# A graph network on Trainium2: row buffers of the first attention sweep, three in place of five

## The chip, the cores and the metric

The kernel runs on one core of one Trainium2 chip. The metric is the device time of one execution in microseconds, lower is better.

## The reference

Four graph layers are added to a stream of node features, one after the other: 12,500 nodes with 128 features, 200,000 edges sorted by their destination. Cut to what matters, with `h` for the activated layernorm of `x` ahead of each layer:

```python
# L0: graph attention, one head (L1 is alike, with four heads and edge terms in the logit)
xw    = h @ W                                            # (12500, 128)
logit = leaky_relu((xw*att_src).sum(-1)[src] + (xw*att_dst).sum(-1)[dst], 0.2)
w     = exp(logit - segment_max(logit, dst)[dst])
out   = segment_sum(w * xw[src], dst) / segment_sum(w, dst)
x     = x + relu(batchnorm(out + bias))
# L2: MLP over [h, segment_sum(edge_attr_128, dst), u]
# L3: relational convolution: sums of (h @ W_type)[src] over dst, by edge type
```

The changed part is the first pass over the edges: for each edge the row `xw[src]` and its logit are fetched, and the weighted rows are summed within each run of edges with the same destination. The same pass also sums `edge_attr_128` by destination, which L2 needs later.

## The kernel before

The edges lie in 128 strands, one for each partition. A group is 16 edges of each strand; there are 98 groups (`NG`), and a sweep over the edges goes through them in order. Three sweeps follow each other, with node work between them: the first attention sweep (L0, the function `attention_edges` with `attr` given), the second (L1, the same function without `attr`) and the relational sweep (L3).

In an attention sweep each engine runs its own program, written out by hand, and semaphores join them. GpSimd (POOL, `gpsimd`) issues 16 indirect DMAs per group (L1111), each of which gathers one table row for each of the 128 partitions into a row buffer. The row buffers are `rows`, `NS` of them, used in turn: group g lies in buffer g % NS. A row is 258 floats wide in the first sweep: 130 gathered, 128 of edge attributes. SyncE (SP, `sync`) loads the edge attributes into the same buffer (L1134), two groups ahead, then the 13 edge features for the second sweep into a double buffer (L1138), and stores each finished group to memory (L1125). ScalarE computes the exponentials. VectorE (`vector`) does the rest for each group: z (L1257, the first instruction that needs the gathered rows), running maxima (L1261 to L1273), the attribute part (L1202 and L1210, twice each), the product of the edge features (L1284, L1296), the weighting (L1290), and the joins that carry the sums from column to column (L1225, L1228, twice each). The second L1228 of a group is the last work on its buffer before the store; it raises `edges_summed`. Group 97, the last one, is done in two halves, with its attribute part ahead of both.

The gathers of group g wait for two things, from g = NS on:

```python
e.wait_ge(*stored[s].at(16 * (g // NS)))   # the store of group g-NS has landed
e.wait_ge(*summed.at(g - NS + 2))          # group g-NS+1 is joined
```

The load of the attributes (`load`) waits for the same store and for the attribute part of group g-NS+1.

After the sweep the border crossing carries sums that go on from one strand to the next. Its work tiles (`decay`, `states`, `xs`, `head`, made by `spare`) lie in row buffers, and wait until these are stored.

Of the kernel before, what the change touches and what calls it, by code (L numbers as in the profile page):

```python
# [15 lines left out]
P = 128  # L16
D = 128
GC = 16
GK = 8
# [46 lines left out]
def build(nc, io, n_nodes, n_edges):  # L66
# [17 lines left out]
    class Layer:  # L84
        def __init__(self, name, heads, edge_terms, beside=0):
            self.name = name
            self.H, self.C = heads, D // heads
            self.NW = heads * (self.C + 1)
            self.M0 = self.NW
            self.A0 = self.NW + heads  # L90
            self.AE = heads if edge_terms else 0
            self.W = self.A0 + self.AE
            self.WN = self.NW + self.AE
            self.WS = self.W + beside
            self.table = dram(f"table_{name}", [NP, self.W])
            self.sums = dram(f"sums_{name}", [EP + NV + 1, self.WS])
            self.dst_logit = dram(f"dst_logit_{name}", [EP + NP, heads])
            self.node_logit = dram(f"node_logit_{name}", [NP, heads])
# [19 lines left out]
    def sem_of(kind, total):  # L118

        if kind not in shared:  # L120
            shared[kind] = [ctx.enter_context(nc.semaphore(kind)), 0]
        signal = Signal(*shared[kind])
        shared[kind][1] += total
        return signal

    def turns(n, depth, slot):

        return (n - slot + depth - 1) // depth

    def buffers(where):  # L130
        def sb(name, shape, dt=F32):
            n_buffers[0] += 1
            return where.enter_context(nc.sbuf_tensor(f"{name}_{n_buffers[0]}", list(shape), dt))
        return sb
# [73 lines left out]
    class Gathers:  # L208


        def __init__(self, NS):
            self.NS = NS
            self.first_half = sem_of("edges_first_half", 16 * GK)
            self.slot = [sem_of(f"edges_gathered{i}", self.total(max(g for g in range(NG) if g % NS == i)))
                         for i in range(NS)]

        def total(self, g):
            return 16 * GC * (g // self.NS + 1) - (16 * GK if g == NG - 1 else 0)

        def landed(self, g, i):  # L220
            return self.first_half if g == NG - 1 and i < GK else self.slot[g % self.NS]

# [829 lines left out]
    def attention_edges(L, sb, dst_l, edge_logit, first, attr=None, feat_dram=None, proj=None):  # L1052

        H, C, NW, M0 = L.H, L.C, L.NW, L.M0
        NS = 6 if attr is None else 5
        last = (NG - 1) % NS
        rows = sb("edge_rows", [P, NS, GC, L.WS])
        z = sb("z", [P, 2, GS, GK, H])
# [12 lines left out]

        def spare(i):

            s = (NG - NS + i) % NS
            return rows[:, s, :, :].rearrange("p k w -> p (k w)"), [stored[s].at(16 * turns(NG, NS, s))]

        (decay, decay_free), (states, states_free), (xs, xs_free), (head, head_free) = [spare(i) for i in (0, 1, 2, NS - 2)]
        free = {"state": states_free, "state2": states_free, "decay": decay_free, "xs": xs_free, "head": head_free}
        heads_of_strands = head[:, 0:GK * L.WS].rearrange("p (k w) -> p k w", k=GK)
        tail = rows[:, last, GC - GK:GC, :]  # L1080
# [1108 lines left out]
    with ctx:  # L2189
# [3 lines left out]
        with ExitStack() as local:  # L2193
            sb = buffers(local)
            dst_l = sb("dst_logit", [P, EC, A.H])
            proj = sb("edge_proj", [P, B.H, EF])
            first_a = Expand(A, sb, dst_l, scattered_a)
            expand_a = expand_a_stage(first_a, proj, sb("w_edge", [P, EF, B.H, B.C]), sb("att_edge", [P, B.H, B.C]))
            edges_a = attention_edges(A, sb, dst_l, edge_logit, first_a, io["ea128"], io["ea13"], proj)
        with ExitStack() as local:  # L2200
            nodes_a = nodes_a_stage(local)
        with ExitStack() as local:
            sb = buffers(local)
            dst_l = sb("dst_logit", [P, EC, B.H])
            first_b = Expand(B, sb, dst_l, scattered_b)
            expand_b = expand_b_stage(first_b, edge_logit)
            edges_b = attention_edges(B, sb, dst_l, edge_logit, first_b)
# [168 lines left out]
```

## Time and profile before

| | |
|---|---|
| time, median of 3 runs (lowest, highest) | 7913.09 us (7904.06, 7922.76) |
| the profiled execution: its own time | 7910.48 us |
| its span (first to last recorded instruction) | 7898.4 us |
| first sweep, from 326.3 us to 2576 us of the span | 2249.7 us |
| second sweep, 2942 to 5120 | 2178 us |
| relational sweep, 5567 to 7740 | 2173 us |
| POOL busy | 5330.2 us (67%) |
| VectorE busy | 3624.6 us (46%) |

The stages follow each other: no work of a later sweep stands in an earlier one, so a microsecond in a sweep is one of the total. The rest of the span, outside the three sweeps, is the preparation of the graph and the node stages.

### The profile page before, as it was taken

The numbers are of one execution on the slowest core, as the hardware profiler recorded it, in microseconds if no ns is written. First come the engines' busy times: TensorE is split into PE (matmuls) and PEld (weight loads), VectorE is DVE, ScalarE is ACT, GpSimd is POOL, SyncE is SP. The second block draws the span as 40 slices with busy tenths as digits, with TensorE's granted clock in tenths as the row PEclk, the third lists the DMA queues.
The fourth block names the chain that finished last, engine by engine and source line by source line (L and its number), as shares of the span: only waits on it lengthen the run. The fifth ranks groups of instructions, "written<-read, shape, count | busy, mean of one in ns | idle before, by whom it ended". The sixth has DMA issues, their size and how long they took to land. (4 is left out here: it accounts for less than half of the span.)

```text
span 7898.4 us, 20407 instructions
## 1 busy us (share of the span) xinstructions
PE 641.1 (8%) x2458; PEld 427.8 (5%) x2458; DVE 3624.6 (46%) x6297; ACT 534.5 (7%) x1434; POOL 5330.2 (67%) x5327
## 2 busy tenths in 40 slices
PE   1100000000000430000000000069200000000000
PEld 1100000000000430000000000034100000000000
DVE  6556666756666565443334433467222222222223
ACT  1100000000000120000000000058000000000000
POOL 5676667666764557777777777721677777777776
PEclk7555555555555665555555555579555555555555
DMA  5356566656665423333333333345333332233232
GB/s 172 117 177 193 179 198 198 198 177 197 199 203 169 152 93 113 107 98 104 104 103 104 101 101 104 101 154 211 124 97 95 95 95 95 90 95 95 94 95 90
DMA packets 324460, 1042.91 MB, mean 132 GB/s; under 512 B 101449, under 2 KB 117964, under 8 KB 286434
## 3 DMA queue, kind: packets, MB, share of 16 engines
q0 software_dynamic: 175072, 371.37, 18.5%
q1 hardware_dynamic: 92914, 452.26, 16.7%
q10 hardware_dynamic: 56336, 217.99, 7.2%
q14 instruction: 119, 0.97, 0.0%
q8 instruction: 19, 0.31, 0.0%
HBM read 527.27 MB, written 513.96 MB: 132 GB/s over the span
## 5 line engine op out<-in xcount | busy, mean ns | idle before, releaser
L2051 POOL DMA_INDIRECT edge_rows<-table_rel,rel_row x1568 | 1601.6, 1021 | 674.5 <-issue 566.2
L1111 POOL DMA_INDIRECT edge_rows<-table_b,src_i x1568 | 1642.4, 1047 | 525.5 <-issue 524.4
L1111 POOL DMA_INDIRECT edge_rows<-table_a,src_i x1568 | 1482.4, 945 | 706.4 <-issue 480.5
L2134 DVE TENSOR_TENSOR edge_rows<-edge_rows,ps 128x1024 f32<-128x1024 f32 x195 | 238.0, 1221 | 1650.4 <-DMA edge_rows<-table_rel,rel_row 1647.1
L1257 DVE TENSOR_TENSOR z<-edge_rows,dst_logit 128x16 f32<-128x16 f32 (+2 forms) x198 | 40.5, 204 | 1177.0 <-DMA edge_rows<-table_b,src_i 1145.1
L1228 DVE TENSOR_TENSOR edge_rows<-edge_rows,ps 128x1032 f32<-128x1032 f32 (+1 forms) x390 | 484.0, 1241 | 190.7 <-remote 142.7
L1225 DVE TENSOR_TENSOR ps<-edge_rows,ps 128x1032 f32<-128x1032 f32 (+1 forms) x390 | 485.6, 1245 | 53.5 <-DVE edge_rows L1228 42.9
L1290 DVE TENSOR_TENSOR edge_rows<-edge_rows,ps 128x2064 f32<-128x2064 f32 (+2 forms) x198 | 456.4, 2305 | 92.6 <-issue 70.2
L1169 ACT ACTIVATE ps<-weight_decay 128x32 f32<-128x32 f32 (+2 forms) x198 | 47.6, 240 | 4105.0 <-issue 2154.1
L844 PE MATMUL ps<-ident,edge_rows 128*128 128x128 f32 x16 | 3.9, 426 | 3907.9 <-DVE edge_rows L1210 2233.3
L1210 DVE TENSOR_TENSOR edge_rows<-edge_rows,ps 128x1024 f32<-128x1024 f32 x195 | 236.8, 1215 | 89.6 <-remote 84.6
L1202 DVE TENSOR_TENSOR ps<-edge_rows,ps 128x1024 f32<-128x1024 f32 x195 | 238.9, 1225 | 59.6 <-DVE edge_rows L1273 59.6
L2120 DVE TENSOR_TENSOR ps<-edge_rows,ps 128x1024 f32<-128x1024 f32 x195 | 239.5, 1228 | 36.0 <-DMA edge_rows<-table_rel,rel_row 29.4
L1327 POOL DMA_INDIRECT node_sums<-sums_b,sum_row x98 | 95.4, 974 | 230.6 <-DVE out_b L1433 169.5
L844 PEld LDWEIGHTS ps<-ident,edge_rows 128*128 128x128 f32 x16 | 3.1, 223 | 3908.5 <-issue 2233.5
L1968 PE MATMUL ps<-w_rel,own_part 128*128 128x512 f32 x392 | 184.3, 607 | 10.5 <-DVE rel L1883 8.9
L949 PE MATMUL ps<-ident,edge_rows 128*1 128x128 f32 (+1 forms) x16 | 3.7, 414 | 2204.8 <-DVE edge_rows L1228 2204.8
L2081 ACT ACTIVATE ps<-keep 128x16 f32<-128x16 f32 x98 | 19.6, 201 | 2111.8 <-issue 1823.0
L1273 DVE TENSOR_TENSOR edge_rows<-weight_decay,z 128x8 f32<-128x8 f32 (+1 forms) x392 | 71.6, 183 | 190.7 <-remote 122.5
L1529 POOL DMA_INDIRECT dst_logit_b<-node_logit_b,start_row x98 | 99.0, 1011 | 83.6 <-DVE node_logit_b L393 55.0
L524 POOL DMA_INDIRECT dst_logit_a<-node_logit_a,start_row x98 | 98.0, 1000 | 79.3 <-ACT node_logit_a L376 44.2
L1327 POOL DMA_INDIRECT node_sums<-sums_a,sum_row x98 | 94.9, 969 | 81.6 <-issue 38.1
(284 smaller groups left out, 2921.8 us busy)
## 6 DMA issues: line engine op xcount, KB each, us to landing
sums_a<-edge_rows SPq DMA_DIRECT2D x98, 2064.0 KB
sums_b<-edge_rows ACTq DMA_DIRECT2D x98, 1120.0 KB
edge_rows<-in_ea SPq DMA_DIRECT2D x98, 1024.0 KB
sums_rel<-edge_rows ACTq DMA_DIRECT2D x98, 1024.0 KB
table_rel<-rel SPq DMA_DIRECT2D x98, 512.0 KB
edge_rows<-table_a,src_i POOLq DMA_INDIRECT x1568
edge_rows<-table_b,src_i POOLq DMA_INDIRECT x1568
edge_rows<-table_rel,rel_row POOLq DMA_INDIRECT x1568
```

The source lines that it names most:

```text
L1111: e.indirect_dma_start(out=rows[:, s, i, 0:L.W], out_offset=None, in_=L.table, in_offset=bass.IndirectOffsetOnAxis(ap=src[:, at:at + 1], a ...
L1202: attr_step.append(then(e.tensor_tensor(old_attr, before(g, t)[:, :, L.W:L.WS], bc(keep_now[:, t, :].unsqueeze(2), [P, GK, D]), ALU.mult)))
L1210: done = e.tensor_tensor(now, now, old_attr, ALU.add)
L1225: done = then(e.tensor_tensor(heads(old), heads(before(g, t)), bc(decay_now.unsqueeze(3), [P, GK, H, C + 1]), ALU.mult))
L1228: done = e.tensor_tensor(now, now, old, ALU.add)
L1290: t_weight = then(e.tensor_tensor(now, now, bc(weights.unsqueeze(3), [P, (end - first) * GK, H, C + 1]), ALU.mult))
L1327: e.indirect_dma_start(out=self.buf[:, k % self.depth, b, :], out_offset=None, in_=self.sums, in_offset=bass.IndirectOffsetOnAxis(ap=sum_r ...
L1529: e.indirect_dma_start(out=B.dst_logit, out_offset=bass.IndirectOffsetOnAxis(ap=start_row[:, j:j + 1], axis=0), in_=node_b[:, j, :], in_of ...
L1968: done = e.matmul(ps[:, 4 + 2 * (j % 2) + h, 0:half * D], own_part[:, j, :], w_rel[:, h * half:(h + 1) * half, :].rearrange("p r d -> p (r ...
L2051: e.indirect_dma_start(out=rows[:, s, i, :], out_offset=None, in_=table_rel, in_offset=bass.IndirectOffsetOnAxis(ap=rel_row[:, at:at + 1], ...
L2120: e.tensor_tensor(old, before, keep_now, ALU.mult).then_inc(step.sem, 1)
L2134: i = e.tensor_tensor(steps(g)[:, t, :, :], steps(g)[:, t, :, :], old, ALU.add)
```

## The change

The first sweep (`attr` given) has three row buffers instead of five. The tiles of the border crossing no longer lie in row buffers but have memory of their own, four tiles of 8 x 258 + 64 floats for each partition, and no wait for a store goes with them. The second sweep keeps its six buffers: its head tile was number NS - 2 = 4 and is 4 now.

```diff
@@ -1052,7 +1052,7 @@
     def attention_edges(L, sb, dst_l, edge_logit, first, attr=None, feat_dram=None, proj=None):
 
         H, C, NW, M0 = L.H, L.C, L.NW, L.M0
-        NS = 6 if attr is None else 5
+        NS = 6 if attr is None else 3
         last = (NG - 1) % NS
         rows = sb("edge_rows", [P, NS, GC, L.WS])
         z = sb("z", [P, 2, GS, GK, H])
@@ -1071,10 +1071,12 @@
 
         def spare(i):
 
+            if attr is not None:
+                return sb(f"border_work{i}", [P, GK * L.WS + 64])[:, :], []
             s = (NG - NS + i) % NS
             return rows[:, s, :, :].rearrange("p k w -> p (k w)"), [stored[s].at(16 * turns(NG, NS, s))]
 
-        (decay, decay_free), (states, states_free), (xs, xs_free), (head, head_free) = [spare(i) for i in (0, 1, 2, NS - 2)]
+        (decay, decay_free), (states, states_free), (xs, xs_free), (head, head_free) = [spare(i) for i in (0, 1, 2, 4)]
```

From L1074 on the changed kernel's lines are numbered two higher. No instruction of the sweep comes or goes; what moves is what instructions wait for.

On POOL, at the start of the first sweep, before. A row is one kind of DMA in program order, with how many follow each other and, in brackets, the semaphores that it waits for (`edges_summed`: joined groups, `edges_stored0`, 1, ...: the store of that buffer):

```order
L1111 DMA edge_rows<-table_a,src_i 128x130 [waits stage_done]
L1111 DMA edge_rows<-table_a,src_i 128x130 x8
L732 DMA first_logit<-node_logit_a,dst_first 128x1
L1111 DMA edge_rows<-table_a,src_i 128x130 x71
L1111 DMA edge_rows<-table_a,src_i 128x130 [waits edges_summed,edges_stored0]
L1111 DMA edge_rows<-table_a,src_i 128x130 x15
L1111 DMA edge_rows<-table_a,src_i 128x130 [waits edges_summed,edges_stored1]
```

The same place of the changed kernel:

```order
L1113 DMA edge_rows<-table_a,src_i 128x130 [waits stage_done]
L1113 DMA edge_rows<-table_a,src_i 128x130 x8
L732 DMA first_logit<-node_logit_a,dst_first 128x1
L1113 DMA edge_rows<-table_a,src_i 128x130 x39
L1113 DMA edge_rows<-table_a,src_i 128x130 [waits edges_summed,edges_stored0]
L1113 DMA edge_rows<-table_a,src_i 128x130 x15
L1113 DMA edge_rows<-table_a,src_i 128x130 [waits edges_summed,edges_stored1]
```

The first gather that waits stood after 80 others, at the sixth group, and stands after 48 now, at the fourth; from there each group's first gather waits, and the stores that it waits for come round in threes.

On SP (SyncE), at the start of the first sweep, before:

```order
L1138 DMA feats<-in_ea 128x208 [waits feats_used]
L1125 DMA sums_a<-edge_rows 128x2x2064 [waits edges_summed,attr_summed]
L1134 DMA edge_rows<-in_ea 128x16x128
L1138 DMA feats<-in_ea 128x208 [waits feats_used]
L1125 DMA sums_a<-edge_rows 128x2x2064 [waits edges_summed,attr_summed]
L1134 DMA edge_rows<-in_ea 128x16x128
L1138 DMA feats<-in_ea 128x208 [waits feats_used]
L1125 DMA sums_a<-edge_rows 128x2x2064 [waits edges_summed,attr_summed]
L1134 DMA edge_rows<-in_ea 128x16x128 [waits attr_summed,edges_stored0]
```

The same place of the changed kernel:

```order
L1140 DMA feats<-in_ea 128x208 [waits feats_used]
L1127 DMA sums_a<-edge_rows 128x2x2064 [waits edges_summed,attr_summed]
L1136 DMA edge_rows<-in_ea 128x16x128 [waits attr_summed,edges_stored0]
L1140 DMA feats<-in_ea 128x208 [waits feats_used]
L1127 DMA sums_a<-edge_rows 128x2x2064 [waits edges_summed,attr_summed]
L1136 DMA edge_rows<-in_ea 128x16x128 [waits attr_summed,edges_stored1]
```

The order of loads and stores is the same. The load of the attributes behind the first store (group 3 of the sweep, counted from 0) waited for nothing, since its buffer was new; now it waits for that very store to land and for the attribute part of the group in work.

## Rows read from the trace of the kernel before

**Rows 1.** The page: busy time by engine; POOL in 40 equal slices, in tenths.

```profile
PE 641.1 (8%) x2458; PEld 427.8 (5%) x2458; DVE 3624.6 (46%) x6297; ACT 534.5 (7%) x1434; POOL 5330.2 (67%) x5327
...
POOL 5676667666764557777777777721677777777776
```

**Rows 2.** Windows by stage, three sweeps: length, busy (count) by engine, PEclk, DMA, GB/s.

```profile
326.30:2576.00 2249.70, 7.50 (x34) 5.09 (x35) 1462.89 (x1979) 42.08 (x200) 1487.02 (x1572) 0.50 0.61 190
...
2942.00:5120.00 2178.00, 1.86 (x8) 0.88 (x8) 898.41 (x1295) 45.99 (x198) 1643.38 (x1569) 0.50 0.36 105
...
5567.00:7740.00 2173.00, 52.62 (x204) 45.17 (x204) 492.13 (x416) 19.62 (x98) 1601.63 (x1568) 0.50 0.30 95
```

**Rows 3.** POOL's gathers by sweep: ns min/median/max, first and last start.

```profile
L1111 POOL DMA_INDIRECT edge_rows<-table_a,src_i x1568: 939/946/990, 326.3 to 2515.7; - x196
L1111 POOL DMA_INDIRECT edge_rows<-table_b,src_i x1568: 941/948/1937, 2942.2 to 5110.2; - x196
L2051 POOL DMA_INDIRECT edge_rows<-table_rel,rel_row x1568: 939/947/1940, 5567.3 to 7734.3; - x196
```

**Rows 4.** Waits in the first sweep: engine, line, releaser: us, times, longest.

```profile
POOL edge_rows L1111 <- issue: 480.5, 1535, 1.2
...
POOL edge_rows L1111 <- DVE edge_rows L1228: 225.9, 33, 8.3
```

**Rows 5.** Gathers counted in windows (lines L1111 and L2051): length, busy (count).

```profile
2942.20:3162.20 220.00, 165.59 (x175) 0.50 0.41 124
4000.00:4224.00 224.00, 169.27 (x160) 0.50 0.35 103
...
5567.30:5787.30 220.00, 166.33 (x176) 0.50 0.33 103
6000.00:6224.00 224.00, 166.17 (x160) 0.50 0.30 94
...
974.10:1243.60 269.50, 181.55 (x192) 0.50 0.62 193
...
326.30:702.80 376.50, 257.16 (x272) 0.50 0.58 175
...
326.30:1240.40 914.10, 620.20 (x656) 0.50 0.61 186
```

**Rows 6.** Timeline of one slow group in the first sweep.

```profile
1187.64 0.18 DVE L1257 TENSOR_TENSOR z<-edge_rows,dst_logit 128x16 f32<-128x16 f32 x1
...
1191.39 1.22 DVE L1210 TENSOR_TENSOR edge_rows<-edge_rows,ps 128x1024 f32<-128x1024 f32 x1 [1.84 <-remote]
...
1210.99 1.23 DVE L1228 TENSOR_TENSOR edge_rows<-edge_rows,ps 128x1032 f32<-128x1032 f32 x1 [2.68 <-remote]
...
1215.64 0.18 DVE L1257 TENSOR_TENSOR z<-edge_rows,dst_logit 128x16 f32<-128x16 f32 x1
```

**Rows 7.** Timeline where POOL starts again, and one fast group.

```profile
1242.96 0.38 SPq L1125 DMA_DIRECT2D sums_a<-edge_rows  x1
1243.43 0.55 SPq L1134 DMA_DIRECT2D edge_rows<-in_ea  x1
1243.64 0.94 POOL L1111 DMA_INDIRECT edge_rows<-table_a,src_i  x1 [7.47 <-DVE edge_rows L1228]
...
1247.20 1.22 DVE L1210 TENSOR_TENSOR edge_rows<-edge_rows,ps 128x1024 f32<-128x1024 f32 x1
...
1252.58 0.33 SPq L1138 DMA_DIRECT2D feats<-in_ea  x1
...
1257.41 0.20 DVE L1257 TENSOR_TENSOR z<-edge_rows,dst_logit 128x16 f32<-128x16 f32 x1
...
1272.04 0.18 DVE L1257 TENSOR_TENSOR z<-edge_rows,dst_logit 128x16 f32<-128x16 f32 x1
```

**Rows 8.** Timeline of the sweep's end, groups 96 and 97.

```profile
2515.75 0.95 POOL L1111 DMA_INDIRECT edge_rows<-table_a,src_i  x1 [0.30 <-issue]
...
2528.72 0.18 DVE L1257 TENSOR_TENSOR z<-edge_rows,dst_logit 128x16 f32<-128x16 f32 x1
...
2551.57 0.16 DVE L1257 TENSOR_TENSOR z<-edge_rows,dst_logit 128x8 f32<-128x8 f32 x1
...
2563.81 1.23 DVE L1228 TENSOR_TENSOR edge_rows<-edge_rows,ps 128x1032 f32<-128x1032 f32 x1
```

## The prediction

> **What bounds the kernel now.** I read the page first, to see which engine is busy: GpSimd (POOL) with 67% of the span, VectorE (DVE) with 46% [rows 1]. Then I cut the span into its stages. The three edge sweeps take 2250, 2178 and 2173 us, and in each of them POOL issues 1568 row gathers [rows 2]. The changed sweep is the first one, 326.3 to 2576. Its first gather starts at 326.3 and its last at 2515.7; each takes about 0.946 us, in all three sweeps alike [rows 3]. The waits of the first sweep come next: POOL stood 33 times, 225.9 us in sum, until VectorE's last join (L1228) of an older group had freed a row buffer; 1535 more times it stood some 0.31 us between two gathers [rows 4]. So an unhindered gather costs 0.946 + 0.31 = 1.25 us and a group of 16 costs 20 us. 1568 x 1.25 + 225.9 = 2186 us accounts for the 2190.4 us from the first gather's start to the last one's end.
>
> At this point it looks as if 225.9 us were there to lose or to win. They are not, and this is the reading on which everything rests. In the second and third sweep, where POOL never waits for a buffer, I counted gathers in windows [rows 5]. Both start at 176 gathers in 220 us (1.25 us each), and later give 160 in 224 us: 1.40 us each, or 22.4 us for a group. In the first sweep, waits included, a stretch holds 192 gathers in 269.5 us: 1.403 us each. So whoever stands idle, the long-run price is 1.40 us a gather. I keep it as a ledger: "debt" = 1.40 x gathers issued - time since the first. The second and third sweep may run up 176 x 1.40 - 220 = 26.4 us and are then held. In the first sweep VectorE pays instead: it has two paces with equal instruction lengths, 28.0 us a group with waits inside (z at 1187.64 and 1215.64) [rows 6] and 14.63 us without (1257.41 and 1272.04) [rows 7]. In the slow pace POOL gets behind a full set of buffers and stands: the debt is paid. I marked where slow spells end and took the debt there: 272 x 1.40 - 376.5 = 4.3 us at 702.8, and 656 x 1.40 - 914.1 = 4.3 us at 1240.4 [rows 5]. After the latter, at 1243.64, POOL starts again and VectorE is at the fast pace [rows 7].
>
> **The change, part by part.**
>
> *Gathers.* With five buffers the gathers of group g wait for the join of group g-4; with three, for that of g-2. They also wait for the store of group g-3, issued one whole VectorE group earlier (at least 14.6 us); even at the stage's mean of 190 GB/s [rows 2] its 2064 KB take 11 us, so this wait adds nothing. POOL will stand more often and in shorter pieces: at the slow pace, after about one group instead of three, it loses 28.0 - 20.8 = 7.2 us a group. But each such wait pays debt. The end of the last gather is 326.3 + 1568 x 1.40 less the debt left then, plus whatever POOL idles with no debt to pay. Debt left before: 2195.2 - 2190.4 = 4.8 us. I take the same afterwards: **0 us**. Bounds: 26.4 us of debt at the end (-21.6) and none (+4.8); idleness with no debt stands as a rival.
>
> *The tail.* From the last gather's end, 2516.7, VectorE still has z of group 96 at 2528.72, group 97 at 2551.57 and the last join's end at 2565.04 [rows 8]: 48.3 us, because POOL was nearly two groups ahead. With three buffers it cannot be. The gathers of group 97 cannot start until the join of group 95 is done, and where gathers set the rhythm they follow those of group 96, about 20 us apart. z of group 96 then starts some 1.2 us after that group's last gather (estimate: the time of one gather), so 18.8 us before the last gather of group 97 ends. From z of group 96 to the last join VectorE works 2565.04 - 2528.72 = 36.3 us, group 97's attribute part among it. Tail 36.3 - 18.8 = 17.5 us, **-31 us**. Bounds: if VectorE is in its slow pace there, the 36.3 us grow by 28.0/14.63 to 69.5, the tail to 51 us: +2; at best only group 97's own 2565.04 - 2551.57 = 13.5 us and the 1.2 us are left: -34.
>
> *Loads of the edge attributes.* The load of group g+2 (L1134) waits for buffers three back: with three buffers, for the store of group g-1 to land and for the attribute part of group g. Before, both were long past, and it went out 0.5 us behind the store (1242.96, 1243.43) [rows 7]. Now it goes out up to some 11 us later (the store at 190 GB/s) or after the second L1210 of group g, at the fast pace 5.5 us behind that store (1247.20 + 1.22), whichever is later. It carries 1024 KB: 5.5 us at that rate. VectorE reads it after z of group g+2, two groups or 29.3 us later at the fastest. Cover: about 13 us; **0 us**. Behind it on SP stand the next load of features, which waits for VectorE about 10 us after z anyway (1252.58 in the shown stretch), and the store of group g, which waits for the join. If the cover were gone, each group would pay what is missing.
>
> *Border tiles.* Four tiles of their own instead of row buffers take four waits away, each for a store; the crossing's last step still waits for all stores before it reads the sums back. **0 us**, at worst one store's time of either sign, 11 us.
>
> Sum: 0 - 31 + 0 + 0 = -31 us on the profiled 7910.5 us (span 7898.4 and 12 around it), which is 2.6 us under the median of the runs shown, 7913.1. From the median: **7882 us**.
>
> A rule speaks against this. The Trainium skill ("Perfetto Trace Analysis", Optimization Strategy) says that consistent bubbles on the engine that should be saturated can mean there is too little SBUF for the next tile, buffer count included. By it POOL's 225.9 us come from too few buffers and fewer would cost more. The trace bears the symptom out (33 waits for a freed buffer), not the cure: two sweeps with six buffers and no such wait run at the same 1.40 us.
>
> **The rivals.**
>
> 1. *Slow spells last as long as now.* Then the bubble is the price. The 12 groups in 269.5 us are n at 28.0 and 12 - n at 14.63, so n = 7. With three buffers POOL cannot save up gathers in the slow groups, so each of the 5 others costs at least 20 us: +27 us in 12 groups, 98 groups have 8.2 times that, +220 us less 31: about 8100 us. Against: slow spells ended at equal debt, and more waiting pays it sooner. Chance 0.07. It is also the price by the rule quoted above.
>
> 2. *Idleness without debt* (the other side). A spell ends at a debt of some 4 us; while VectorE finishes its slow group POOL stands on and could pass zero. Now it stands up to 7.2 us in each slow group right to the spell's end, instead of in some. If 5 us a spell are wasted, over some 10 spells, +50 - 31: about 7932 us. It decides from about 3 us a spell. Against: before, too, POOL stood 7.47 us at a spell's end and the debt stayed positive. Chance 0.18.
>
> 3. *VectorE never falls slow*, because it now waits for gathers at nearly every group as it does in the second sweep. Then POOL runs at 1.25 us to a debt of 26.4 us and is held at 1.40: the last gather ends 21.6 us earlier, -21.6 - 31: about 7861 us. Speaks for it: sweeps two and three, where POOL is held at that debt. Against: the slow pace shows in the midst of VectorE's own chain, as 1.8 to 2.7 us before single instructions [rows 6], not where it waits for gathers. Chance 0.15.
>
> 4. *Nothing to see*: a slow pace at the very end keeps the tail at its 48 us, or the buffers never matter: 7905 to 7916 us. Chance 0.18.
>
> My forecast, the ledger unchanged and a shorter tail, -14 to -45 us: chance 0.42.
>
> **How the numbers follow.** About 0.2% (16 us) is what a measurement here can tell. Faster: 0.42 + 0.15, less 0.02 for the forecast's edge at -14: 0.55. Slower: 0.18 + 0.07 = 0.25, less 0.03 for waste that barely outweighs the tail: 0.22. Within: the rest, 0.23. The likeliest case alone covers 7868 to 7899. The range goes down past rival 3 to 7852 and up past rival 2 to 7942; it leaves out rival 1, and a tenth for ends beyond.
>
> **What would show it.** Right: first to last gather still about 2190 us in the first sweep; POOL's waits for L1228 more in number but near 225 us in sum; the 28 us pace still in spells, each ending near 4 us of debt; the last L1228 some 18 us after the last gather; no wait of VectorE for the attribute load. Wrong: first to last gather over 2200 us (rivals 1 and 2: the sum of POOL's waits tells which), VectorE at 20 us a group to the end (rival 3), or waits of VectorE for the load at L1134's new line.

## The result and the profile after

The changed kernel takes 7841.95 us (median of 8 runs, 7831.08 to 7861.13), the kernel before 7906.27 us (median of 10 runs). The ratio is 0.9919, 95% interval 0.9907 to 0.9932: 0.8% or 64 us faster. The forecast was 7882 us and the range ended at 7852: the sign was right, the gain was twice the forecast.

The profiled execution took 7837.22 us (span 7824.4), 74 us less span than before. The gathers of the three sweeps in the kernel after; the columns are those of [rows 3]:

```profile
L1113 POOL DMA_INDIRECT edge_rows<-table_a,src_i x1568: 938/944/2591, 328.0 to 2475.3; - x196
L1113 POOL DMA_INDIRECT edge_rows<-table_b,src_i x1568: 940/946/1944, 2865.6 to 5033.3; - x196
L2053 POOL DMA_INDIRECT edge_rows<-table_rel,rel_row x1568: 940/944/1949, 5493.2 to 7659.6; - x196
```

The first sweep's gathers end 2148.2 us after the first one's start (2475.3 + 0.9 - 328.0), before 2190.4: **-42 us**. The second and the relational sweep are as long as before to within a microsecond [rows 3]. The end of the first sweep in the timeline after:

```profile
2475.25 0.94 POOL L1113 DMA_INDIRECT edge_rows<-table_a,src_i  x1 [0.30 <-issue]
2478.88 0.16 DVE L1259 TENSOR_TENSOR z<-edge_rows,dst_logit 128x8 f32<-128x8 f32 x1
...
2491.12 1.23 DVE L1230 TENSOR_TENSOR edge_rows<-edge_rows,ps 128x1032 f32<-128x1032 f32 x1
```

The tail, from the last gather's end (2476.2) to the last join's end (2492.35), is 16.2 us, before 48.3 [rows 8]: **-32 us**. What is between the last join and the first gather of the second sweep went from 377.2 to 373.3 us: -4 us. The first gather starts 1.7 us later than before, and what follows 2865.6 is 2.6 us longer. -42.3 - 32.1 - 3.9 + 1.7 + 2.6 gives the 74.0 us.

The waits in the first sweep, kernel before, beside those of [rows 4] (VectorE's, which I did not read for the forecast). Behind the arrow stands what ended the wait; "issue" is a wait for nothing that the profile shows, "remote" one for something outside the recorded work of this core:

```profile
DVE edge_rows L1228 <- remote: 142.7, 53, 3.4
DVE edge_rows L1273 <- remote: 109.1, 57, 2.3
DVE edge_rows L1210 <- remote: 84.6, 46, 2.0
...
DVE z L1257 <- DMA edge_rows<-table_a,src_i: 27.1, 4, 13.2
```

The same waits in the kernel after:

```profile
POOL edge_rows L1113 <- issue: 504.1, 1527, 8.7
DVE z L1259 <- DMA edge_rows<-table_a,src_i: 375.0, 66, 9.7
POOL edge_rows L1113 <- DVE edge_rows L1230: 161.8, 41, 8.7
DVE edge_rows L1230 <- issue: 70.3, 33, 2.7
...
DVE edge_rows L1275 <- remote: 23.3, 10, 2.6
DVE edge_rows L1230 <- remote: 19.6, 8, 2.7
```

These rows show two things. With three buffers POOL waits for VectorE more often (41 times, before 33) but for less time in sum: 161.8 us, before 225.9 [rows 4]. With 24 us more of "issue", that is the 42 us. Among the "issue" are two stops of 8.7 and 8.1 us ahead of a group's first gather, for which the profile names no releaser. And VectorE's waits changed places. Before, it waited for gathers 4 times in 27 us, and inside its own chain in front of L1228, L1273 and L1210 (336 us in these three rows, 433 us with every releaser of the three lines), which is most of the 28 us pace of [rows 6]. After, it waits for gathers 66 times in 375 us, and the waits in front of the same three lines (L1230, L1275 and L1212 now) have fallen to 173 us. The pace is counted here by the time from the start of a group's z to the end of its last join; a group is called slow when that is over 24 us. 49 of 97 groups were slow before, 14 are after.

### The profile page after: what moved, and what is told of

It reads as the page before. It is cut to its first block and busy times, and to the rows that moved or that the text cites. A ratio compares the mean times of both kernels' runs of the same rounds, so it can differ in the third digit from the quotient of the medians.

```text
span 7824.4 us, 20407 instructions
## 1 busy us (share of the span) xinstructions
PE 641.2 (8%) x2458; PEld 427.3 (5%) x2458; DVE 3610.9 (46%) x6297; ACT 534.1 (7%) x1434; POOL 5331.7 (68%) x5327
## 5 line engine op out<-in xcount | busy, mean ns | idle before, releaser
L1230 DVE TENSOR_TENSOR edge_rows<-edge_rows,ps 128x1032 f32<-128x1032 f32 (+1 forms) x390 | 484.0, 1241 | 110.0 <-issue 71.0
L1212 DVE TENSOR_TENSOR edge_rows<-edge_rows,ps 128x1024 f32<-128x1024 f32 x195 | 236.6, 1213 | 26.1 <-DVE weight_decay L1269 16.8
L532 POOL DMA_INDIRECT piece<-dst_float,q_i x99 | 94.3, 953 | 51.5 <-issue 27.7
```

Source lines behind the costliest of these rows:

```text
L1212: done = e.tensor_tensor(now, now, old_attr, ALU.add)
L1230: done = e.tensor_tensor(now, now, old, ALU.add)
```

## The experiments

All edits below are to the first sweep unless a text says otherwise. The stages follow each other, so some kernels hold one experiment in each sweep.

**Which part of the change does it?** The lead alone, with five buffers and the loads as before:

```diff
+                if attr is not None and 3 <= g:
+                    e.wait_ge(*summed.at(g - 1))
                 for i in range(GC):
```

> The kernel before (five buffers), in which the gathers of the first sweep also wait for the join of group g-2, as three buffers make them. Loads and border tiles as before. Theory A (the lead of POOL over VectorE is what counts: a slow spell of VectorE lasts until POOL has stood still, and with a short lead it stands sooner): the first sweep's gathers take about 2148 us from first to last, as in the changed kernel, against 2190 us before, the tail is about 16 us against 48 us, and the kernel is 60 to 75 us faster than before. Rival B (the later load of the attributes, or the smaller memory, made the gathers faster): gathers stay near 2190 us, only the tail shrinks, and the kernel is about 30 us faster.

Measured: 0.9886 (0.9845 to 0.9928; four runs, 7768.84 to 7833.10 us), gathers 2130.6 us. Six slow groups.

```profile
DVE z L1259 <- DMA edge_rows<-table_a,src_i: 489.8, 60, 13.5
POOL edge_rows L1113 <- DVE edge_rows L1230: 129.4, 38, 8.8
```

One more wait for POOL, and nothing else, gives all of the gain. POOL stands less because of it: 97 us less for VectorE, 35 us more under "issue" (515.1 us). The 18 us between its gathers and the changed kernel's are within what its runs differ by. The later loads alone:

```diff
                         e.wait_ge(*attr_summed.at(g - NS + 2))
+                    if g >= 3:
+                        e.wait_ge(*stored[(g - 3) % NS].at(16 * ((g - 3) // NS + 1)))
+                        e.wait_ge(*attr_summed.at(g - 1))
```

> The kernel before, in which the load of the attributes in the first sweep also waits for the store of group g-1 and the attribute part of group g, as three buffers make it. Gathers as before. Theory A (the lead counts): within 10 us of before. Rival B (the later load counts): gathers about 42 us shorter, and the kernel about as much faster.

Measured: 1.0012 (0.9998 to 1.0026), gathers 2189.1 us, 48 slow groups: the loads do nothing, as forecast. Four buffers:

```diff
-        NS = 6 if attr is None else 5
+        NS = 6 if attr is None else 4
...
+            if i == 4 and attr is not None:
+                return sb("border_work", [P, GK * L.WS + 64])[:, :], []
```

> Four row buffers in the first sweep; one border tile with memory of its own, the other three in row buffers. Theory A (the lead counts): between the two kernels, gathers 2160 to 2180 us, a tail of about 32 us, the kernel 25 to 50 us faster than before. A ledger of 1.40 us a gather with a larger credit gives no order by buffers: gathers anywhere from 2145 to 2195 us.

Measured: 0.9976 (0.9965 to 0.9988), gathers 2183.6 us, 47 slow groups. The sign is as expected, but the kernel is only 22 us faster and the gathers are over the expected range: the tail (25.2 us) is most of the gain, and a lead of three still leaves VectorE in its slow pace. The border tiles alone were not tried.

**What is the slow pace?** Five more instructions of VectorE a group, in the kernel before:

```diff
+                if attr is not None:
+                    for i in range(5):
+                        e.wait_ge(*step.at(step.n))
+                        then(e.memset(idle[:, :], 0.0))
```

> The kernel before; VectorE does five more instructions at the end of each group of the first sweep, each a fill of 16 numbers that waits for the one ahead. Theory P (a slow spell has a price per instruction, 1.40 us each, 28.0 us for the 20 of a group): a slow group takes 25 x 1.40 = 35.0 us, a fast one some 15 to 16 us. Rival Q (a slow spell stretches the waits for other engines or for memory): a slow group takes about 28 to 30 us.

Measured: 1.0027 (1.0016 to 1.0037), gathers 2214.1 us. One slow group of this kernel, and the fills at its end:

```profile
939.79 0.17 DVE L1258 TENSOR_TENSOR z<-edge_rows,dst_logit 128x16 f32<-128x16 f32 x1 [0.62 <-issue]
...
970.60 0.07 DVE L1307 MEMSET idle<- 128x16 f32 x1 [1.58 <-remote]
972.00 0.07 DVE L1307 MEMSET idle<- 128x16 f32 x1 [1.33 <-DVE idle L1307]
973.41 0.07 DVE L1307 MEMSET idle<- 128x16 f32 x1 [1.34 <-DVE idle L1307]
974.79 0.17 DVE L1258 TENSOR_TENSOR z<-edge_rows,dst_logit 128x16 f32<-128x16 f32 x1 [1.31 <-issue]
```

974.79 - 939.79 = 35.0 us, 25 instructions of 1.40 us each. A fill that works for 0.07 us costs 1.40 us here. So the slow pace is a price per instruction, not per work and not a wait for data. For the longer instructions of the chain this is a mean over the group: some follow each other at once, and others stand for up to 2.7 us [rows 6]. The gathers' 2214 us also lie over the 2195 us that the ledger allows at most unless POOL idles for nothing.

**Short stops of POOL.** In three buffers, POOL also waits now and then for the landing of its own last gathers. The edit, shown with the 4 of the first sweep; the second sweep has 5 and the relational one 10 in its place:

```diff
+                if g and g % 4 == 0:
+                    gathers.wait(e, g - 1)
```

> The changed kernel (three buffers); besides, POOL waits until the last gather of the group before has landed, in the first sweep ahead of every fourth group, in the second ahead of every fifth, in the relational sweep ahead of every tenth. One wait should last 1 to 5 us. Theory A, in the form that whatever backlog gathers leave is worked off within a few microseconds of POOL's standing: the second sweep is never held at 1.40 us a gather, 1568 x 1.25 + 19 x 2 = about 2000 us against 2168 us, the relational sweep 9 waits, about 1980 us; the first sweep has fewer slow groups, 2030 to 2120 us. The ledger of the prediction (1.40 us a gather whoever stands): second and relational sweep stay at 2168 us.

Measured: 0.9853 (0.9837 to 0.9870). First sweep 2089.4 us and 2 slow groups, within the range expected. Second and relational sweep 2168.5 and 2167.9 us, not the 2000 and 1980 us of theory A: there the ledger of the prediction holds. The same stops with five buffers and their long lead:

```diff
+                if attr is not None and g and g % 4 == 0:
+                    gathers.wait(e, g - 1)
```

> The kernel before, five buffers; in the first sweep POOL waits for the landing of the group before ahead of every fourth group. Theory A (what counts is that POOL stops for some microseconds before VectorE falls slow; the short lead only brings the stops on): gathers about 2090 us as with three buffers and the same wait, a tail of 16 to 30 us, the kernel about 110 us faster than before. Rival C (the short lead itself, VectorE standing for gathers in each group, keeps it fast): gathers stay over 2150 us.

Measured: 0.9995 (0.9985 to 1.0005), gathers 2192.7 us, 48 slow groups. The stops alone do nothing; the run is as its rival C has it, by which VectorE has to stand for its gathers. Longer stops:

```diff
+                if attr is not None and g and g % 4 == 0:
+                    e.wait_ge(*attr_summed.at(g))
+                if attr is None and g and g % 8 == 0:
+                    e.wait_ge(*summed.at(g))
...
+                if g and g % 5 == 0:
+                    e.wait_ge(*summed.at(g))
```

> The changed kernel with longer stops of POOL. First sweep: ahead of every fourth group it waits for the attribute part of the group before (about 7 us). Second sweep: ahead of every eighth group for the last join of the group before (about 11 us). Relational sweep: ahead of every fifth for the same (about 6.5 us). Theory R (a stop of more than about 3 us, after which slow spells of VectorE were seen to end, clears the whole debt): relational sweep 98 x (100 + 6.5)/5 = about 2090 us, second sweep 98 x (160 + 11)/8 = about 2095 us, first sweep 98 x (80 + 7)/4 = about 2130 us. The ledger (a stop pays its own length and no more): second and relational sweep 2168 us still.

Measured: 0.9949 (0.9926 to 0.9972). First sweep 2185.6 us with no slow group: VectorE is fast, but the stops took 8 to 12 us each, not 7, and cost more than they gave. Second and relational sweep 2173.4 and 2167.3 us: a stop pays its own length and no more, so theory R fell. With five buffers, and with fewer fills in the other sweeps:

```diff
+                if attr is not None and g and g % 4 == 0:
+                    e.wait_ge(*attr_summed.at(g))
```

> The kernel before (five buffers). First sweep: ahead of every fourth group POOL waits for the attribute part of the group before, some 7 us, so that VectorE has caught up at these points whatever its pace. Theory A (being at most about one group apart at these points is what counts, not the number of buffers): gathers near 2130 us. If the ledger holds with five buffers in any case: about 2190 us. Second sweep: VectorE does 4 more fills of 16 numbers at a group's end (17 instructions). Relational sweep: 10 more (14). Theory V (of the two engines the one with more instructions in a group is held: POOL issues 16 gathers): the second sweep shows slow groups of VectorE of 17 x 1.40 = 23.8 us, the relational sweep stays held at 22.4 us by POOL.

Measured: 1.0082 (1.0061 to 1.0102), gathers 2254.5 us, no slow group: the stops, 10 to 14 us each, made it slower than before with a fast VectorE. Neither expectation met it. What it adds: five buffers do not by themselves make VectorE slow; being brought in step every fourth group kept it fast. In the second sweep, z of its groups with 17 instructions:

```profile
3711.20 0.20 DVE L1260 TENSOR_TENSOR z<-edge_rows,dst_logit 128x64 f32<-128x64 f32 x1 [1.32 <-issue]
3735.01 0.20 DVE L1260 TENSOR_TENSOR z<-edge_rows,dst_logit 128x64 f32<-128x64 f32 x1 [1.33 <-issue]
3758.80 0.20 DVE L1260 TENSOR_TENSOR z<-edge_rows,dst_logit 128x64 f32<-128x64 f32 x1 [1.32 <-issue]
```

23.8 us apart, 17 x 1.40, as most groups of that sweep are; the relational sweep with 14 was held by POOL at 22.4 us, 2167.9 us. Both as theory V expected.

**The same in the other sweeps.** Three kernels gave the other two sweeps 20 instructions of VectorE a group (fills as above, 7 and 16), the lead of two, then the stops, then the loads and the busy time of the first sweep.

The lead in both (the stops after it belong to the second kernel and the third), and the load of the third in the second sweep:

```diff
+                if g >= 3:
+                    e.wait_ge(*summed.at(g - 1))
+                if g and g % 3 == 0:
+                    gathers.wait(e, g - 1)
...
+                    e.dma_start(beside_tile[:, :, :], io["ea128"][:, g, :, :]).then_inc(beside_loaded.sem, 16)
```

> The changed kernel. First sweep: POOL waits for the landing of the group before ahead of every third group: 98 x (60 + 4.5)/3 = about 2107 us if VectorE stays fast. Second sweep: 7 more fills at a group's end (20 instructions), and the gathers wait for the join of group g-2, though there are six buffers. Relational sweep: 16 more fills (20 instructions) and the same wait. Theory A (with VectorE held, a lead of two beats a long one): second sweep 2120 to 2160 us, against 2191 us with the long lead; relational sweep 2110 to 2150 us against 2182 us. Rival (the gain belongs to the first sweep's loads and stores): both within 15 us of those.

> The changed kernel. Second sweep: 7 more fills of 16 numbers at a group's end (20 instructions of VectorE, as in the first sweep), a lead of two groups, and ahead of every third group POOL waits for the landing of the group before. Relational sweep: 16 more fills (20 instructions), the same lead, the same wait. Theory W (20 instructions, the short lead and the short stops are what frees the first sweep from 1.40 us a gather): both sweeps at 98 x (60 + 2.5)/3 = about 2045 us, 2110 us at most. Rival (something else of the first sweep does): the ledger holds, 2160 to 2200 us in both.

> As the run ahead of it (lead of two, landing waits, 20 instructions in both sweeps), and one more thing in each. Second sweep: SyncE loads 1024 KB of edge attributes a group into a tile that nothing reads. Relational sweep: the 16 fills are of 512 numbers, so that VectorE is busy for some 14 us of a group, as in the first sweep, not 6. If the DMA load of the first sweep frees it: second sweep below 2110 us. If the busy time of VectorE does: relational sweep below 2110 us. If neither: both 2160 to 2200 us.

The gathers in the kernel with the lead of two in all sweeps:

```profile
L1118 POOL DMA_INDIRECT edge_rows<-table_a,src_i x1568: 941/947/2443, 325.1 to 2403.3; - x196
L1118 POOL DMA_INDIRECT edge_rows<-table_b,src_i x1568: 941/947/999, 2806.7 to 5004.5; - x196
L2065 POOL DMA_INDIRECT edge_rows<-table_rel,rel_row x1568: 941/947/957, 5444.5 to 7625.9; - x196
```

2198.8 and 2182.3 us in the second and third row; with the stops 2197.0 and 2188.3; with loads or wide fills besides 2198.3 and 2198.4. All lie between 2182 and 2199 us, 1.39 to 1.40 us a gather. Theory A and theory W do not reach beyond the first sweep, and neither the loads alone nor VectorE's busy time alone is what sets that sweep free. The two together, and the first sweep's larger stores, were not tried. (The first of the three over two runs: 0.989, 0.9861 to 0.9920, all of it from the first sweep. The other two ran once each and have no ratio.)

**How many stops?** In three buffers, ahead of every fifth, seventh, second and third group; with five buffers and the lead of two, ahead of every fourth and sixth. The edit is that of the short stops, with another number:

```diff
+                if attr is not None and g and g % 3 == 0:
+                    gathers.wait(e, g - 1)
```

The two kernels with five buffers have the wait of the first experiment besides. The first two of the group also change another sweep: stores issued by SyncE and 16 fills in the one, 7 fills in the other.

> The changed kernel. First sweep: POOL waits for the landing of the group before ahead of every fifth group. Second sweep: the stores of sums are issued by SyncE, not ScalarE. Relational sweep: VectorE does 16 more fills of 16 numbers at the end of each group. First sweep, theory A (a short stop of POOL keeps VectorE out of its slow pace): 4 groups at 20.0 us and one at 24.5, so 98 x 20.9 = 2048 us from first to last gather; if a slow spell starts first, some 2090 to 2150 us. Second sweep: if the queue of the stores holds POOL at 1.40 us, below 2100 us, otherwise 2168 us. Relational sweep: if POOL is held because VectorE issues little there (4 instructions a group, against 20 in the first sweep, where POOL is not held), below 2100 us; otherwise 2168 us.

> The changed kernel. First sweep: POOL waits for the landing of the group before ahead of every seventh group. Second sweep: VectorE does 7 more fills of 16 numbers at the end of each group, 20 instructions in all, as many as in the first sweep. First sweep, theory A: 6 groups at 20.0 us and one at 24.5, 98 x 20.65 = 2023 us if VectorE stays fast for seven groups; since spells began 70 to 110 us after a stop in the changed kernel, I rather expect 2060 to 2130 us. Second sweep: below 2100 us if VectorE's instructions keep POOL from being held at 1.40 us, otherwise 2168 us.

> The kernel before with five buffers; in the first sweep both waits: for the join of group g-2, and, ahead of every fourth group, for the landing of the group before. Theory A (the lead and the stops count, not the number of buffers): gathers about 2090 us, the kernel about 120 us faster than before, as with three buffers and the same stops. If the later loads matter beside them: between 2090 and 2130 us. Second sweep: VectorE does 2 more fills at a group's end (15 instructions); theory V: POOL is held as before, 2168 us.

> The changed kernel (three buffers); in the first sweep POOL waits for the landing of the group before ahead of every second group. One stop about 2.2 us: 98 x 21.1 = 2068 us from first to last gather if VectorE stays out of its slow pace, as with a lead of two and the landing wait ahead of every fourth group in five buffers (2074 us); the kernel 130 to 145 us faster than before. If more stops only cost more: 2089 us and above.

> The changed kernel (three buffers); in the first sweep POOL waits for the landing of the group before ahead of every third group, nothing else. Theory A (VectorE stays at its fast pace as long as it stands for its gathers between groups, and POOL then pays only its own short stops): first to last gather 2075 to 2095 us, at most 6 slow groups of VectorE, the kernel 120 to 140 us faster than before. Theory L (the ledger of 1.40 us a gather): 2169 us at least.

> The kernel before with five buffers, a lead of two, and in the first sweep the landing wait ahead of every sixth group. Theory A, if the lead alone lets VectorE stand for its gathers: 98 x 20.5 = about 2010 to 2060 us. If the stops are needed as often as ahead of every fourth group: between 2074 us (every fourth) and 2130 us (none), with slow groups coming back.

Measured, from the first gather to the last in the first sweep; the ratio is that of the whole kernel to the one before:

| first sweep | gathers, us | slow groups of 97 | ratio (95% interval) |
|---|---|---|---|
| before | 2190.4 | 49 | 1 |
| changed kernel | 2148.2 | 14 | 0.9919 (0.9907 to 0.9932) |
| three buffers, stop ahead of every 7th | 2139.2 | 13 | 0.9950 (0.9932 to 0.9967), second sweep 2191.5 us |
| every 5th | 2099.6 | 3 | 0.9917 (0.9901 to 0.9934), relational sweep 2181.9 us |
| every 4th | 2089.4 | 2 | 0.9853 (0.9837 to 0.9870) |
| every 3rd | 2033.1 | 0 | 0.9788 (0.9767 to 0.9808) |
| every 2nd | 2210.4 | 0 | 0.9992 (0.9983 to 1.0002) |
| five buffers, lead of two, every 4th | 2074.2 | 0 | 0.9831 (0.9814 to 0.9847) |
| five buffers, lead of two, every 6th | 2110.0 | 2 | 0.9834 (0.9815 to 0.9853) |

Fewer slow groups go with shorter gathers, as long as POOL's own stops cost less than they save. The figures expected by theory A were missed both ways: 2033 us against 2075 to 2095, 2139 us against 2060 to 2130, and 2210 us against 2068. The waits in the kernel that stops ahead of every third group, the fastest of all (median 7736.59 us of 5 runs, 7723.99 to 7758.95; before in the same runs 7909.39):

```profile
DVE z L1261 <- DMA edge_rows<-table_a,src_i: 568.0, 95, 9.7
POOL edge_rows L1115 <- issue: 474.4, 1537, 2.4
POOL edge_rows L1115 <- DMA edge_rows<-table_a,src_i: 74.4, 29, 4.9
```

VectorE stands for its gathers ahead of 95 of its groups, and POOL's stops come to 74.4 us: 1568 x 1.25 + 74 = 2034 us. No wait over 0.3 us inside VectorE's chain is left. With a stop ahead of every second group a stop costs 5.5 us, not 2.6:

```profile
  DMA edge_rows<-table_a,src_i: 265.1, 48
```

VectorE is as fast there, but the stop meets a store that is already on its way and waits longer for its landing. One stop of this kernel, with SyncE's store (SPq) ahead of it, and then one of the kernel with every third stop; the number in brackets is the stop:

```profile
467.38 0.38 SPq L1129 DMA_DIRECT2D sums_a<-edge_rows  x1
475.28 0.94 POOL L1115 DMA_INDIRECT edge_rows<-table_a,src_i  x1 [5.75 <-DMA edge_rows<-table_a,src_i]
...
1019.61 0.38 SPq L1129 DMA_DIRECT2D sums_a<-edge_rows  x1
1022.21 0.94 POOL L1115 DMA_INDIRECT edge_rows<-table_a,src_i  x1 [2.47 <-DMA edge_rows<-table_a,src_i]
```

In the first kernel 47 of the 48 stops begin 2.1 to 2.8 us behind the issue of a store and last 5.5 to 6.0 us; the one with no store lasts 1.8 us. In the second 31 of 32 begin within 1 us of that issue, either side, and last 2.3 to 2.8 us. That the store is what lengthens the landing is read from this, not tried.

The result of every third stop is not repeated exactly: the first sweep of the three kernels with the same stops there and other changes later on took 2079.1, 2077.1 and 2088.5 us, with 3, 3 and 6 slow groups.

In the second sweep of the kernel with every seventh stop VectorE had 20 instructions, and z came 28.0 us apart in spells (20 x 1.40); with 15, in the kernel with the lead of two and every fourth, POOL was held at 22.4 us and the sweep took 2168.4 us. Who issued the stores made no difference (2168.4 us).

## Why the prediction was wrong

- *What bounds it: POOL's gathers, 1.25 us each plus its standing.* Right. 1960 + 161.8 + 24 = 2146 us, measured 2148.2.
- *The ledger: "whoever stands idle, the long-run price is 1.40 us a gather".* This is the step that failed. It gave "0 us" for the gathers, with -21.6 us as the most that could be won; measured -42.3. In the kernel after, the debt at the end is 1568 x 1.40 - 2148.2 = 47 us, over the 26.4 us at which POOL is held in the other sweeps, and POOL is not held at 1.40 us: eleven groups in a row ran at 1.27 us a gather, short stops included, while the debt went from 13 to 35 us (496 x 1.40 - 681.5 and 672 x 1.40 - 905.8). The whole stretch and these eleven groups, counted as in [rows 5]:

```profile
328.00:2476.20 2148.20, 1481.24 (x1568) 0.50 0.63 197
1009.50:1233.80 224.30, 166.04 (x176) 0.50 0.67 210
```

  In the second and relational sweep the ledger kept within 5 us of its bounds under every change tried, in 17 kernels: 2167 to 2173 us where POOL was held, against 2169 with 26.4 us of debt, and 2182 to 2199 us where VectorE was, against 2195 at most. For the first sweep I took two equal numbers, 1.403 and 1.40, for one law. There it is none: 25 instructions in place of 20 moved the first sweep to 2214 us, a short lead to 2148 and 2130, stops besides to 2033.
- *VectorE's slow pace as the way in which the debt is paid.* Wrong in direction. It is not a payment that POOL's waits shorten; it is what makes POOL wait. Rival 3 had the mechanism, "because it now waits for gathers at nearly every group", and a chance of 0.15. It came in part: VectorE waits at 66 groups, and 14 groups are still slow. Its time, 7861 us, still held POOL to 26.4 us of debt, and so its gain was too small as well.
- *The tail, -31 us.* Right: -32.1 us, by the working given. The sign of the forecast rests on this term alone; that the gathers moved the same way was luck.
- *The loads, 0.* Right: shown by the run that delays only them, and VectorE has no wait for the load.
- *The border tiles, 0.* The stretch after the last join is 4 us shorter. Not tried apart, within the bound.
- *Rival 1 and the rule on bubbles.* The Trainium skill ("Perfetto Trace Analysis", Optimization Strategy) says that consistent bubbles can mean too few buffers. Here more buffers were not the cure: POOL's waits for VectorE shrank from 225.9 us to 161.8 us with two buffers fewer, and to 129.4 us with five buffers and the lead of two. The trace and the rule agree on the symptom alone.
- *Rivals 2 and 4* did not come: POOL's standing went down, not up, and the tail did shorten.

**What the runs show in its place.** With a long lead, VectorE finds the next groups ready, does them without a pause, and drops into the price of 1.40 us an instruction: 28 us a group, more than POOL's 20; then POOL runs out of buffers and stands. With a lead of two VectorE has to stand for its gathers between groups, mostly keeps its 14.6 us, and POOL loses less. That the lead is the cause is shown (one wait added, nothing else moved). That the standing is what keeps VectorE fast is read from the waits of these kernels; five buffers, brought in step every fourth group, kept it fast too. Two things stay open. Why standing for gathers keeps VectorE out of the slow pace in the first sweep, while with as many instructions, the same lead, stops, and a load or the busy time besides it does not in the other two. And what the 1.40 us is: no event of the trace stands for it, and as every run comes with a recorded span, none tells whether the recording has a part in it.

## What to carry to other kernels

Before a producer's wait is put down to too few buffers, look at the consumer's pace with and without a backlog; here the consumer was slower with one, and a shorter lead made both faster. A rate that fits three stages counts as a law only once an experiment on each stage has failed to move it; two stages that hold to it say nothing of the third. Put a term on the consumer's inner waits, too: 336 us of them stood in three rows that the forecast did not read.

## What the runs showed of the hardware

In its slow pace VectorE takes 1.40 us an instruction as the mean of a group, and as much for a fill that works 0.07 us (35.0 us for 25 instructions, 28.0 for 20, 23.8 for 17). In the second and relational sweep it depends on the number of instructions which engine is held. With 4, 13, 14 and 15 instructions of VectorE a group, against POOL's 16 gathers, POOL goes at 1.40 us a gather (2167 to 2173 us in all). With 17 and 20 VectorE falls into spells of 1.40 us an instruction, and the sweep takes 2182 to 2199 us. The landing that a stop waits for took 1.8 us with no store under way, 2.3 to 2.8 us with one issued within 1 us, and 5.5 to 6.0 us with one issued 2.1 to 2.8 us before.
